# The value products of an attention in one slot of TensorE's order, with new orders of the streams

### What is the reference?

```python
q, k, v = heads(x, Wq), heads(kv, Wk), heads(kv, Wv)
scores = jnp.einsum('bhqd,bhkd->bhqk', q, k) / jnp.sqrt(hd)
scores = scores + bias            # causal, a table of relative positions, blocks, or none
attn = jax.nn.softmax(scores, axis=-1)
out = jnp.einsum('bhqk,bhkd->bhqd', attn, v)
out = out.transpose(0, 2, 1, 3).reshape(B, T, D) @ w_o.T + b_o
```

### What was edited?

The four VA steps of an attention become one behind the last TR. It waits for the eviction of each group and issues its products, group by group, into one bank. The K projection that is made early for the next attention moves from behind the third VA to behind the third TR. The strings of ORDER (the turns on TensorE, ScalarE, VectorE, GpSimd and the DMA queue, and the banks) are all replaced, and the leads become (0, 39, 78, 117) from (0, 43, 87, 130) in phase 1 and (0, 18, 27, 40) from (0, 20, 30, 45) in phase 2. Instructions and their shapes stay the same. The diff without the strings:

```diff
-LEAD = {1: (0, 43, 87, 130), 2: (0, 20, 30, 45)}
+LEAD = {1: (0, 39, 78, 117), 2: (0, 18, 27, 40)}
...
@@ -186,12 +186,10 @@
 
 def taken(kind, o):
 
-    if kind in ("FB", "T", "Q", "K", "V", "LEN", "LENOK", "TR", "OT", "AT", "O", "F1", "U", "X6", "KEEP1", "KEEP2", "KEEP3"):
+    if kind in ("FB", "T", "Q", "K", "V", "LEN", "LENOK", "TR", "VA", "OT", "AT", "O", "F1", "U", "X6", "KEEP1", "KEEP2", "KEEP3"):
         return 1
     if kind == "SC":
         return GROUPS
-    if kind == "VA":
-        return 1 if o["g"] == 0 else 0
     if kind == "F2":
         return 1 if o["m"] == 0 else 0
     return 0
@@ -208,7 +206,7 @@
         return [] if s.kind in ("MASK0", "RES", "CTXM", "LN", "AFF", "KX", "M") else [""]
     if engine == "act":
         mine = (s.kind in ("T", "AT", "F1", "U", "KEEP2", "TR") or s.kind == "K" and s.lenmask
-                or s.kind == "Q" and not s.keep or s.kind == "VA" and s.g == GROUPS - 1)
+                or s.kind == "Q" and not s.keep or s.kind == "VA")
         return [""] if mine else []
     if engine == "pool":
         return ["rstd"] if s.kind == "LN" else ["residual"] if s.kind in ("O", "X6") or last else ["sub"] if s.kind == "M" else []
@@ -233,7 +231,7 @@
                 s = Step(kind, j, self.per[j], **o)
                 s.takes = taken(kind, o)
                 s.before = dict(last)
-                if kind in ("VA", "F2") and not s.takes:
+                if kind == "F2" and not s.takes:
                     s.begin = last[kind]
                 last[kind] = s.begin
                 if kind in ("F1", "TR"):
@@ -313,8 +311,7 @@
     o = dict(heads=heads, scores=scores, lenmask=lenmask, tab=tab)
     steps = [("SC", o)] + ([("SL", o)] if lenmask else []) + ahead.get("SC", [])
     made = 0
-    for turn in (("M", 0), ("M", 1), ("TR", 0), ("M", 2), ("TR", 1), ("VA", 0), ("M", 3), ("TR", 2), ("VA", 1),
-                 ("TR", 3), ("VA", 2), ("VA", 3)):
+    for turn in (("M", 0), ("M", 1), ("TR", 0), ("M", 2), ("TR", 1), ("M", 3), ("TR", 2), ("TR", 3), ("VA", 0)):
         kind, g = turn
         made += kind == "M"
         steps.append((kind, dict(o, g=g, first=g + 1 - made)))
@@ -341,7 +338,7 @@
 def early_kv(k, v, kb, heads, load=None):
 
     o = dict(heads=heads, src="cT", load=load)
-    return {"VA2": [("K", dict(o, w=k, b=kb)), ("KX", dict(heads=heads, b=kb))]}, [("V", dict(o, w=v))]
+    return {"TR2": [("K", dict(o, w=k, b=kb)), ("KX", dict(heads=heads, b=kb))]}, [("V", dict(o, w=v))]
 
 
 def out_proj(w, b, res, dst, ahead=[]):
@@ -808,19 +805,17 @@
                     fill(mm, ph, s, it)
                 elif s.kind == "VA":
 
-                    if s.g == 0:
-                        copied(ph, s, it, "V")
-                        take(ph, s, it)
-                    copied(ph, s, it, "TR%d" % s.g)
-                    out = bank[ph.bank(s, it)[0]]
+                    copied(ph, s, it, "V")
+                    out = take(ph, s, it)
                     per_group = s.heads // GROUPS
                     width = P // per_group
                     v = heads_of(b, s.heads)
-                    for h in range(per_group):
-                        mm = pe.matmul(out[h * width:(h + 1) * width, s.g * S:(s.g + 1) * S], v[:, s.g * per_group + h, :],
-                                       b["score"][:, s.g, h, :], start=True, stop=True)
-                    if s.g == GROUPS - 1:
-                        fill(mm, ph, s, it)
+                    for g in range(GROUPS):
+                        copied(ph, s, it, "TR%d" % g)
+                        for h in range(per_group):
+                            mm = pe.matmul(out[h * width:(h + 1) * width, g * S:(g + 1) * S], v[:, g * per_group + h, :],
+                                           b["score"][:, g, h, :], start=True, stop=True)
+                    fill(mm, ph, s, it)
                 elif s.kind == "OT":
 
                     out = take(ph, s, it)
```

More of the change, by code:

```diff
@@ L31 @@
 BANKS = 8
-LEAD = {1: (0, 43, 87, 130), 2: (0, 20, 30, 45)}
+LEAD = {1: (0, 39, 78, 117), 2: (0, 18, 27, 40)}
 ORDER = {
     1: {
[L35 to L54, removed]
-    },
-    2: {
[L57 to L64, removed]
@@ new lines @@
+        "pe": ("3230201310311310023300220221320121021030102312130221232332312211010321310310130223030130313201310312"
+                "0110123110313001122322331211201303321221300002032123012123330223000021022301032221221203123030210010"
+                "1313320101200310020312132020310232332100110121012123020223201331313301030211303113231031031303202020"
+                "3210221310331230310133131103200320313101200221323113301332030223322223001210300303202321022321321211"
+                "12020121"),
@@ new lines @@
+        "act": ("3020213013132201021010302123322332211010131301302233133120130110103203132232132110120130102323212303"
+                "2000022031322212213032001011002112302103223030031011012123202231313100011233112333010302200311313310"
+                "331202300230110221131330332022300211300032023212232120203211"),
+        "dve": ("1030101310101300100323223121220121101210110123103213200221012323133100100030030323223101201011101033"
+                "0202331323223023000100001010023232303110312122203030321131321232133330301200001022121213330232322031"
+                "3100102202023031133131233330300312233203131232102022122110100023131113133332200202123212113000330221"
+                "223323232212021213302023012121211311"),
@@ new lines @@
+        "pool": ("1102030301222121103113122213333100300032122211101323023030020100213102222021011213330301301021322210"
+                "03013211331330030130313200221210132313302100230302322220323023211311"),
+        "sp": "2333222110110030",
+        "bank": ("1201457325357625473065123754164020314607125314365245076124507036771613526715242613572406705432057614"
+                "3123462464210354672174521275742610504007620352160342576160146710216736014265675350103542170546310524"
+                "0735247025716432071062704157324601712463051237046153572030472450632517451570746034736120762710746325"
+                "7404306437271201756246043044367412305371456720514643742063541243062143570650621507364215716415246751"
+                "3073025463170507343006254703367037164560771325327152512435651567"),
+    },
@@ new lines @@
+    2: {
+        "pe": ("0113201213021010310333230233122023020021203310303213021022011312122312021330331303211122233301211000"
+                "3110322023021202133101200301203203201131"),
+        "act": "121302013333322122020201033020121211212103320331312113100003032212021233000303230111",
+        "dve": "0100133231212001020103002330322121013310300330312311212320300203223322312211013300203121131112120232",
+        "pool": "030132321220003032211011033231321120030032212120330332111012",
+        "sp": "0032321110122330",
+        "bank": ("3740562452436710452350636275643725160520615472547162305714064740252317462010740173506502142367405120"
+                "351637124651740271463750623417016105617256365271046535241061"),
```

### What did one profiled run look like?

How to read it: one execution, slowest core, us unless ns; L and a number is a source line. 1 busy time by engine, 2 the same in 40 slices (tenths; PEclk the granted TensorE clock), 3 DMA queues, 4 the chain that set the end, 5 groups by cost and what they waited for, 6 DMA issues and landing times.

```text
span 3675.5 us, 85946 instructions
## 1 busy us (share of the span) xinstructions
PE 3408.8 (93%) x31154; PEld 2750.5 (75%) x31154; DVE 2256.0 (61%) x12091; ACT 1551.3 (42%) x3878; POOL 1519.3 (41%) x1874
## 2 busy tenths in 40 slices
PE   6799989989999998999999899898797999999998
PEld 4577767777777777777777677776596888888886
DVE  3666766766666666676666676765104666566663
ACT  1344444444444444444444444444212444444443
POOL 1344444443444444444444444443102544444453
PEclk8899999999999999999999999999658999999999
DMA  5000000000000000000000000000200000000000
GB/s 200 3 6 6 6 6 8 6 9 6 6 6 6 8 6 9 6 8 5 6 11 7 6 8 6 8 4 3 88 0 9 13 24 22 24 22 24 19 12 11
DMA packets 38596, 59.24 MB, mean 16 GB/s; under 512 B 4528, under 2 KB 36528, under 8 KB 37040
## 3 DMA queue, kind: packets, MB, share of 16 engines
q1 hardware_dynamic: 38192, 53.82, 4.5%
HBM read 44.34 MB, written 9.47 MB: 15 GB/s over the span
## 4 chain that ended last, share of the span: by engine, by line
PE 84%; ACT 5%; issue 5%; DVE 4%; DMA 1%; POOL 1%; SPq 0%; DVEq 0%; POOLq 0%; ACTq 0%
PE B L752 14%; PE B L807 12%; PE B L852 11%; PE B L863 10%; PE B L820 9%; PE B L786 7%; PE B L759 6%; PE B L842 4%; PE B L742 4%; PE B L829 3%; ACT xT L978 2%; ACT score L995 1%; PE B L835 1%; DVE score L1147 1%; PE B L767 1%
## 5 line engine op out<-in xcount | busy, mean ns | idle before, releaser
L674 POOL TENSOR_TENSOR score<-score,nmax 128x512 f32<-128x512 f32 (+1 forms) x1024 | 1004.4, 996 | 842.4 <-DVE nmax L1147 841.1
L995 ACT ACTIVATE score<-B 128x512 f32<-128x512 f32 (+1 forms) x1024 | 576.8, 571 | 708.8 <-PE B L807 704.2
L807 PE MATMUL B<-const_sb,score 128*128 128x128 f32 x3840 | 603.1, 282 | 42.4 <-POOL score L674 16.5
L668 POOL TENSOR_TENSOR rstd<-var,half 128x1 f32<-128x1 f32 x449 | 254.1, 567 | 870.6 <-DVE var L1230 868.7
L807 PEld LDWEIGHTS B<-const_sb,score 128*128 128x128 f32 x3840 | 433.4, 142 | 162.3 <-issue 93.4
L852 PE MATMUL B<-xT,w_sb 128*128 128x128 f32 x3328 | 443.0, 282 | 23.5 <-ACT xT L978 21.0
L1147 DVE CUSTOM_DVE_ANT_0 score<-B,const_sb 128x128 f32<-128x128 f32 x1792 | 401.6, 286 | 76.0 <-PE B L786 40.5
L852 PEld LDWEIGHTS B<-xT,w_sb 128*128 128x128 f32 x3328 | 403.6, 194 | 58.7 <-issue 28.3
L820 PE MATMUL B<-score,V 128*32 128x128 f32 (+1 forms) x7680 | 425.3, 287 | 21.7 <-ACT score L995 10.8
L752 PE MATMUL B<-xT,w_sb 128*128 128x128 f32 x3072 | 420.6, 284 | 23.6 <-ACT xT L978 14.2
L978 ACT ACTIVATE xT<-B,cols_sb 128x128 f32<-128x128 f32 x770 | 309.3, 455 | 311.9 <-PE B L742 310.5
(11 more groups left out here) (135 smaller groups left out, 4421.1 us busy)
## 6 DMA issues: line engine op xcount, KB each, us to landing
cs<-in_ctx_in_dram SPq DMA_DIRECT2D x64, 128.0 KB, 3.1
w_sb<-in_w_in_dram SPq DMA_DIRECT2D x1, 7168.0 KB, 30.0
w_sb<-in_w_in_dram SPq DMA_DIRECT2D x1, 4224.0 KB, 14.1
x<-in_x_dram SPq DMA_DIRECT2D x32, 128.0 KB, 2.1
x<-cn SPq DMA_DIRECT2D x32, 128.0 KB, 2.0
x<-x SPq DMA_DIRECT2D x32, 128.0 KB, 2.1
e<-mod SPq DMA_DIRECT2D x32, 128.0 KB, 3.6
out_dram<-cn SPq DMA_DIRECT2D x32, 128.0 KB, 2.1
```

Of the source, the lines that this page charges most:

```text
L674: pool.tensor_tensor(sc, sc, b["nmax"][:, s.g, 0:n].unsqueeze(2).to_broadcast([P, n, S]), ALU.subtract).then_inc(sub_ready[j], 1)
L807: mm = pe.transpose(out[:, h * S:(h + 1) * S], b["score"][:, s.g, h, :], ident)
L995: act.activation(b["score"][:, s.g, 0:wide, :].rearrange("p h t -> p (h t)"), src[:, 0:wide * S], ACT.Exp, scale=-1.0).then_inc(free, 1)
```

### How long did it take before?

| | before |
|---|---|
| median of 3 runs | 3680.25 us (3680.07 to 3682.05) |
| the profiled execution | 3677.5 us, span 3675.5 us, granted clock 0.963 |
| PE busy | 3408.8 us (93%) |
| PEld busy | 2750.5 us (75%) |
| DVE, ACT, POOL busy | 2256.0, 1551.3, 1519.3 us |
| chain that ended last | PE 84%, ACT 5%, issue 5%, DVE 4% |
| L820 PE (value products) | x7680, busy 425.3 us, 287 ns mean, idle before 21.7 us |
| L820 PEld | busy 172.2 us, idle before 204.0 us |
| PE busy in phase 2, from 2820 to 3670 us | 836.10 of 850 us, granted clock 0.99 |

### What happened to the run time?

The kernel now needs 5.0% less time.

| | before | after |
|---|---|---|
| median, on the same chip | 3681.15 us (3680.07 to 3683.05, 4 runs) | 3495.91 us (3494.02 to 3496.52, 4 runs) |
| ratio, 95% interval | | 0.9495 (0.9479 to 0.9512) |
| span of the profiled execution | 3675.5 us | 3494.0 us |
| PE busy; span less PE busy | 3408.8; 266.7 us | 3236.5; 257.5 us |
| separate runs of value products in TensorE's program order, phase 1 + phase 2 | 665 + 238 = 903 | 184 + 64 = 248 |

The account below looks back on a forecast made before the run. The prediction took TensorE's own occupied time to set the end: 540 switches fewer at 0.33 us are 178 us, less a fifth (some 38 us) leaves 140 us, so 3540 us, range 3490 to 3605 us.

Parts of the forecast that it names:

- What bounds the kernel: Phase 1: TensorE is busy for 2357 of 2550 us with 84% of the chain on it, so its occupied time sets the end.
- How many switches go: TensorE, value products: about 800 separate runs before, at most 256 after, so at least 540 switches fewer.
- What one costs: TensorE, around a value group: 0.13 us in the group, 0.10 behind, 0.10 ahead; 0.33 us a switch, 178 us for 540.
- What is lost on the way: Streams' waits: small groups filled gaps and chains stay as long, so a fifth, some 38 us, does not reach the end.
- The way to the other side: New stream order fits waits badly, TensorE's idle grows by more than 178 us, ending near 3720 us; chance of slower 0.05.
- The earlier K: K projection made early for the next attention: its earlier turn was claimed to cost nothing that could be found.

### Why was the prediction right, and where it was off?

The prediction was 3540 us with a range of 3490 to 3605; measured were 3495.91 us, near the lower end, 185 us off where 140 were forecast. The main cause of the gain is that TensorE switches less between full-array matmuls and the packed value products (32 columns each, 64 in the attention with 8 heads): 655 separate runs of value products fewer (903 to 248), at 0.277 us each, are 181 of the 185 us. The price comes from a pair of kernels with the same work and the same turns, which put 768 full-array transposes ahead of the value products (3585.77 us) or between their groups (3796.52 us): 210.75 us for 760 switches. Fewer switches give the whole gain only together with the new order of the streams: with the products merged in the old turns the kernel took 3587.03 us, 89 us off. The new order alone would give next to nothing by an estimate: the kernel with the transposes between the groups has that order and 1016 runs, and less the transposes (90 to 96 us) and 113 runs (31 us) it stands at 3670 to 3675 us, against 3676.11 us for the kernel before on its chip.

- **What bounds the kernel.** The prediction said that TensorE's own occupied time sets the end. Right: the 768 transposes added ahead of the value products moved the end of the changed kernel by 89.9 us, 0.117 us each, no less than the 0.11 that one occupies. PE stayed at 93% of the span.
- **How many switches go.** It counted at least 540 from the pauses of the weight loads (703, and some 100 with a named releaser). TensorE's program order has 903 runs before and 248 after, 655 fewer. The pauses undercounted, as some 100 runs begin without one; the count of runs is to be had from the order of the program. This term was a sixth too small. The score products, packed in 32 rows, hardly take part: they stand in 286 runs before and 272 after.
- **What one costs.** It read 0.33 us in three parts from the timeline (0.13 in the group, 0.10 behind, 0.10 ahead). The reading is right for a group among projections, but not for all. Among transposes, which follow 508 of the 903 runs, the same three parts are 0.13, 0.06 and 0.09, in sum 0.28 us, and the pair of kernels with transposes measured 0.277. So 0.33 was too dear as a mean and 0.277 is a lower end. It was in part luck that the sum before the discount, 540 times 0.33 or 178 us, lies close to the gain: too few switches and too high a price cancelled.
- **What is lost on the way.** This term of the sum was wrong in size. The prediction took off a fifth, 38 us, because the small groups filled gaps and the streams' chains stay as long. With the merge alone in the old turns that loss is real and larger: the kernel took 3587.03 us, 89 us off where 647 runs fewer would give 179, and the time in which PE is not busy grew from 266.7 to 317.5 us. But the change also brings new turns, and in those little is lost: the same idle time is 257.5 us. An estimate: some 200 of the 655 runs that went were followed by projections or feed-forward products. At 0.33 us for these and 0.28 for the others TensorE saved some 195 us, of which about 10 did not come through. So the discount belonged to a change without a new order. The new order of the streams, with the early K, is worth 91 us on top of the merge (3587.03 to 3495.91; 97 by the ratios to the kernel before), 81 us of it ahead of the scan.
- **By stage the sum holds too.** At the lower price, 481 runs fewer ahead of the scan are 133 us, measured 131.5; behind it 174 fewer are 48 us, measured 50.1.
- **The way to the other side.** The prediction feared that the new order would fit the waits worse. With the products merged it fits them better than the old turns do, by 60 us of PE's idle time (317.5 against 257.5).
- **The earlier K.** "Cost nothing" was neither shown nor refuted. No run moved K alone. How the 91 us divide between TensorE's turns, those of the other engines, the banks and K is open as well. The turns that the merge empties account for little of them: work put back in the turns that the merge empties in the old order cost 62.6 us, the same work ahead of the value products 75.9 us, and in the new order 89.9 us. The difference that the place makes is 13 us, of some 90 that the old order fails to give.

### What carries over to other kernels?

Count how often TensorE's program goes from full-array matmuls to packed ones and back. Here it paid to hold a group of short packed products back until its neighbours were ready, since a group alone costs more for its switch (0.28 to 0.33 us) than for its products (0.22 us). When a merge shortens a program whose turns are fixed, lay out the turns anew: here the merge in the old turns gave 89 us and with new turns 185. To price a suspected switch, put the same dummy work once in front of the products and once between them: all but the switch cancels. Use the neighbours that the kernel has, as the price depends on them.

### What did the runs show of the hardware?

A group of four products with 32 columns each, 128 by 128 in f32, adds 0.22 us behind another such group, and more than that when it stands between full-array matmuls: 0.28 us among transposes, 0.33 us among projections. The pause shows as 0.20 us of "issue" before the next full weight load, with no releaser named, and a projection behind the group takes 0.10 us longer (1.16 against 1.06 us), a block of transposes 0.06 us. Since the records of PE overlap, most of the cost hides inside of busy time: 172 us of the 181.5 us by which the span fell stand in PE's busy row, and only 9 in its idle time. A share of 93% busy did not mean that 93% was work.
